# Bilinear weights in a PSUM bank of their own, and one reduction over the four corners in place of two adds

## What was changed

The weights `wt` move from SBUF to a PSUM bank. Five 128-pixel blocks no longer find room in the PSUM banks that are left, so the last half chunk of each row is turned after the four full ones, through the first quarter of the same bank once ScalarE has copied it; the products of the four full chunks and of the rest are split accordingly, with two more semaphores. The gathered entries are laid tap first, group second, and a single `tensor_reduce` sums the four corners straight into `srow` in place of two `tensor_tensor` adds. Some semaphores of the setup are merged.

```diff
-        wt = sb("wt", [P, ROWS, GK, 4])
...
-        ptl_ = ctx.enter_context(nc.psum_tensor("ptl", [P, 4, W], F32))
-        ptl = ptl_[0:C, 0:2, :]
+        wtb = ctx.enter_context(nc.psum_tensor("wtb", [P, 512], F32))
+        wt = wtb[:, 0:ROWS * GK * 4].rearrange("p (r k q) -> p r k q", r=ROWS, q=4)
...
-                                gat[r][:, k, :], None, table[b][0:NENT * ENTRY].rearrange("(n e) -> n e", e=ENTRY),
+                                gat[r][:, k % K9 * G + k // K9, :], None, table[b][0:NENT * ENTRY].rearrange("(n e) -> n e", e=ENTRY),
...
+                        act.wait_ge(turned_full, v + 1)
+                        act.wait_ge(rows_used, v + 1)
+                        nc.scalar.activation(stt[r % 2][:, 0:4, 1:W + 1], pt[:], ACT.Copy).then_inc(full_ready, 1)
+                        yield 3 * r + 3
                         act.wait_ge(turned, v + 3)
-                        act.wait_ge(rows_used, v + 1)
-                        nc.scalar.activation(stt[r % 2][:, 0:4, 1:W + 1], pt[:], ACT.Copy)
-                        nc.scalar.activation(stt[r % 2][0:C, 4, 1:W + 1], ptl[:, r % 2, :], ACT.Copy)\
+                        nc.scalar.activation(stt[r % 2][0:C, 4, 1:W + 1], pt[0:C, 0, :], ACT.Copy)\
                             .then_inc(st_ready, 1)
...
+                def turn_rest(r):
+                    nc.tensor.transpose(pt[0:C, 0, :], srow[r % 2][:, (MCH - 1) * P:KC], M["ident"])\
+                        .then_inc(turned, 1)
...
                         else:
-                            products(own, 1, r % 2)
+                            products(own, 1, r % 2, full)
+                            turn_rest(r)
                             yield 3 * r + 4
                             pe.wait_ge(pair_added, 2 * n + own + 2)
-                            products(other, 3, r % 2, start=True).then_inc(rows_used, 1)
+                            products(other, 3, r % 2, full, start=True)
+                            pe.wait_ge(st_ready, v + 1)
+                            products(own, 1, r % 2, rest)
+                            products(other, 3, r % 2, rest).then_inc(rows_used, 1)
...
                     tt(g4, g4, wb, ALU.mult).then_inc(weighted, 1)
                     yield 3 * r + 1
-                    dve.wait_ge(weighted, 2 * v + 1)
+                    dve.wait_ge(weighted, v + 1)
                     if give:
                         give_weights(v, r)
-                    tt(gat[r][:, :, 0:2 * CG], gat[r][:, :, 0:2 * CG], gat[r][:, :, 2 * CG:], ALU.add)\
-                        .then_inc(weighted, 1)
                     yield 3 * r + 2
-                    dve.wait_ge(weighted, 2 * v + 2)
                     dve.wait_ge(turned, v + 1)
-                    dst = srow[r % 2][:].rearrange("p (k g c) -> p g k c", g=G, c=CG)
-                    src = gat[r][:].rearrange("p (g k) e -> p g k e", g=G)
-                    tt(dst, src[:, :, :, 0:CG], src[:, :, :, CG:2 * CG], ALU.add).then_inc(summed, 1)
+                    nc.vector.tensor_reduce(srow[r % 2][:].rearrange("p (s c) -> p s c", c=CG),
+                                            gat[r][:].rearrange("p s (q c) -> p s c q", q=4), AX.X, ALU.add)\
+                        .then_inc(summed, 1)
```

More of the change, by code:

```diff
@@ L285, in build @@
         pt = ctx.enter_context(nc.psum_tensor("pt", [P, 4, W], F32))
-        ptl_ = ctx.enter_context(nc.psum_tensor("ptl", [P, 4, W], F32))
-        ptl = ptl_[0:C, 0:2, :]
+        wtb = ctx.enter_context(nc.psum_tensor("wtb", [P, 512], F32))
+        wt = wtb[:, 0:ROWS * GK * 4].rearrange("p (r k q) -> p r k q", r=ROWS, q=4)
         acc = [ctx.enter_context(nc.psum_tensor(f"acc{i}", [P, 512], F32)) for i in range(2)]
-        banks = [a[:] for a in (*PB, *acc)] + [a[:].rearrange("p a w -> p (a w)") for a in (pt, ptl_)]
-        loaded, zeroed, composed, biases, wk_ready = sems("loaded", "zeroed", "composed", "biases", "wk_ready")
+        banks = [a[:] for a in (*PB, *acc)] + [pt[:].rearrange("p a w -> p (a w)"), wtb[:]]
+        loaded, composed, wk_ready = sems("loaded", "composed", "wk_ready")
         (xb_in,) = sems("xb_in")
-        N_LOAD = 11
+        N_LOAD, N_ZERO = 11, 4
         with nc.Block() as block:
@@ L308, in _ @@
                 for t in (wk, zero, stt[0], stt[1]):
-                    nc.gpsimd.memset(t[:], 0.0).then_inc(zeroed, 1)
-                pool.wait_ge(zeroed, 4)
+                    nc.gpsimd.memset(t[:], 0.0).then_inc(wk_ready, 1)
+                pool.wait_ge(wk_ready, N_ZERO)
             @block.vector
@@ L318, in _ @@
                 nc.vector.tensor_copy(cw0[:, 8:12, :], PB[1][:, 0:256])
-                dve.wait_ge(biases, 1)
+                dve.wait_ge(composed, 2)
                 nc.vector.tensor_copy(b0, PB[2][:, 0:1])
@@ L342, in _ @@
                                           stop=(m == MCH - 1))
-                mm.then_inc(biases, 1)
+                mm.then_inc(composed, 1)
         (met,) = sems("met")
@@ L362, in build @@
             "weighted", "summed", "turned", "st_ready", "rows_used", "pair_done", "pair_added", "xr_in", "x2_out")
+        turned_full, full_ready = sems("turned_full", "full_ready")
         padded_c, entries_zeroed = sems("padded_c", "entries_zeroed")
@@ L441, in _ @@
                                 .then_inc(wk_ready, 1)
-                pool.wait_ge(wk_ready, MCH * K9)
+                pool.wait_ge(wk_ready, N_ZERO + MCH * K9)
                 def step(n, b):
@@ L1070, in close, with turn_full, products @@
                         mm(banks[2 * u + 1], M["wf"], ym[u]).then_inc(c_o_p, 1)
-                def turn(v, r):
+                def turn_full(v, r):
                     pe.wait_ge(summed, v + ROWS + 1)
[L1077 to L1083, removed]
+                    for m in range(MCH - 1):
+                        ins = nc.tensor.transpose(pt[:, m, :], srow[r % 2][:, m * P:(m + 1) * P], M["ident"])
+                    ins.then_inc(turned_full, 1)
+                def turn_rest(r):
+                    nc.tensor.transpose(pt[0:C, 0, :], srow[r % 2][:, (MCH - 1) * P:KC], M["ident"])\
+                        .then_inc(turned, 1)
+                def products(a, block_at, s, chunks, start=False):
+                    for m in chunks:
+                        kk = P if m < MCH - 1 else C
                         for dx in range(3):
@@ L1095, in step @@
                     first = isinstance(i, int) and i == 0
+                    full, rest = range(MCH - 1), (MCH - 1,)
                     for r in range(ROWS):
@@ L1099, in step @@
                         yield 3 * r + 2
-                        turn(v, r)
+                        turn_full(v, r)
                         yield 3 * r + 3
-                        pe.wait_ge(st_ready, v + 1)
+                        pe.wait_ge(full_ready, v + 1)
                         if r % 2 == 0:
-                            last = nothing(other) if first and r == 0 else products(other, 0, r % 2)
+                            opening = first and r == 0
+                            if not opening:
+                                products(other, 0, r % 2, full)
+                            turn_rest(r)
+                            products(own, 2, r % 2, full, start=opening)
+                            yield 3 * r + 4
+                            pe.wait_ge(st_ready, v + 1)
+                            last = nothing(other) if opening else products(other, 0, r % 2, rest)
                             last.then_inc(pair_done, 1)
-                            yield 3 * r + 4
-                            products(own, 2, r % 2, start=first and r == 0).then_inc(rows_used, 1)
-                        else:
-                            products(own, 1, r % 2)
+                            products(own, 2, r % 2, rest).then_inc(rows_used, 1)
+                        else:
+                            products(own, 1, r % 2, full)
+                            turn_rest(r)
                             yield 3 * r + 4
                             pe.wait_ge(pair_added, 2 * n + own + 2)
-                            products(other, 3, r % 2, start=True).then_inc(rows_used, 1)
+                            products(other, 3, r % 2, full, start=True)
+                            pe.wait_ge(st_ready, v + 1)
+                            products(own, 1, r % 2, rest)
+                            products(other, 3, r % 2, rest).then_inc(rows_used, 1)
                     if isinstance(n, int) and n == STEPS - 1:
@@ L1117, in start @@
                 def start():
-                    pe.wait_ge(wk_ready, MCH * K9)
+                    pe.wait_ge(wk_ready, N_ZERO + MCH * K9)
                     nothing(1, start=True)
@@ L1358, in xy, with groups @@
                         return a[:].rearrange("p r (k c) -> p r k c", c=2)[:, :, :, c]
+                    def groups(a):
+                        return a.rearrange("p r (g k) -> p r g k", g=G)
                     dve.wait_ge(off_in, 16 * n + 16)
@@ L1373, in indices @@
```

(3 more changed lines are left out.)

## The computation

```python
wa = (x1 - x) * (y1 - y)
wb = (x1 - x) * (y - y0)
wc = (x - x0) * (y1 - y)
wd = (x - x0) * (y - y0)
...
out = wa[..., None] * gather(y0i, x0i) + wb[..., None] * gather(y1i, x0i) \
    + wc[..., None] * gather(y0i, x1i) + wd[..., None] * gather(y1i, x1i)
...
sampled = _bilinear_sample(xi, loc)
s = sampled.reshape(B, H, W, K * K * Cg)
s = _conv_same(s, dw_w[g], dw_b[g], groups=Kin)
s = _conv_same(s, pw_w[g], pw_b[g])
```

## Where the time went without the edit

| | |
|---|---|
| time, median of 3 | 13376.6 us |
| span of the profiled execution | 13375.1 us |
| POOL busy | 9661.0 us (72%) |
| POOL gathers, L451, x9216 | 9636.5 us, mean 1046 ns; idle before them 3010.1 us, of it 2804.4 us issue |
| first and last gather start | 242.7 us, 12686.7 us |
| POOL gathers waiting for DVE | 202.1 us for the indices (L1382, 2 times), 3.7 us for the sums (L1418, 12 times) |
| PE busy | 8114.2 us (61%) |
| DVE busy | 4255.4 us (32%) |
| ACT busy | 1677.8 us (13%) |
| DVE L1406, weighting multiply, x512 | mean 2557 ns |
| DVE L1411, first corner add, x512 | mean 1351 ns |
| DVE L1418, second corner add, x512 | mean 759 ns |
| DVE idle before L1382 until gathers landed | 7107.6 us |
| chain that ended last | POOL 71%, issue 22%, PE 3%, others 1% or less each |

### Profiler output for the unedited kernel

The page is one execution under the profiler, slowest core; times in us unless marked ns, Lnnn a source line. Parts: engine busy times, 40 slices in busy tenths (PEclk is TensorE's granted clock), DMA queues, the critical chain, the costliest instruction groups (busy, mean ns, idle before and its releaser), DMA issues.

```text
span 13375.1 us, 136898 instructions
## 1 busy us (share of the span) xinstructions
PE 8114.2 (61%) x46082; PEld 6501.7 (49%) x46082; DVE 4255.4 (32%) x6850; ACT 1677.8 (13%) x3045; POOL 9661.0 (72%) x9269
## 2 busy tenths in 40 slices
PE   5666667666467765554457665654456675655487
PEld 3444445444456644444346654444446654444473
DVE  3233333333233332232233333232233333233233
ACT  1001101011010112110010011210000011210015
POOL 2777777777777777777777777777777777777700
PEclk7787778777678777776678777777678787777688
DMA  3333434334233422332233422332224422332164
GB/s 103 92 84 102 115 83 120 103 91 117 66 118 132 136 61 72 102 92 57 59 98 132 158 62 66 93 102 66 53 74 134 159 86 59 85 109 76 50 239 127
DMA packets 1033598, 1315.00 MB, mean 98 GB/s; under 512 B 186529, under 2 KB 831329, under 8 KB 1015969
## 3 DMA queue, kind: packets, MB, share of 16 engines
q0 software_dynamic: 294912, 604.57, 17.3%
q1 hardware_dynamic: 661664, 657.15, 15.0%
q10 hardware_dynamic: 76800, 50.34, 1.2%
HBM read 1082.07 MB, written 292.16 MB: 103 GB/s over the span
## 4 chain that ended last, share of the span: by engine, by line
POOL 71%; issue 22%; PE 3%; DMA 1%; DVE 1%; ACT 0%; SPq 0%; POOLq 0%; DVEq 0%; ACTq 0%; PEld 0%; PEldq 0%
POOL gat L451 71%; PE stage L982 2%; PE stage L885 1%; DMA table<-room 0%; PE acc L885 0%; DMA room<-b_d 0%; POOLq L449 0%; PE pt L885 0%; PE ptl L885 0%; PE stage L937 0%; POOLq L447 0%; POOLq L457 0%; DMA room<-x 0%; ACT room L776 0%; PE acc L1085 0%
## 5 line engine op out<-in xcount | busy, mean ns | idle before, releaser
L451 POOL DMA_INDIRECT gat<-table,idx x9216 | 9636.5, 1046 | 3010.1 <-issue 2804.4
L1085 PE MATMUL acc<-stt,wk 128*128 128x128 f32 (+1 forms) x30600 | 4502.0, 311 | 315.6 <-ACT stt L863 315.6
L1085 PEld LDWEIGHTS acc<-stt,wk 128*128 128x128 f32 (+1 forms) x30600 | 4259.1, 221 | 744.1 <-ACT stt L863 445.2
L1078 PE MATMUL pt<-mat,srow 128*128 128x128 f32 x2048 | 524.3, 405 | 3993.4 <-DVE srow L1418 3992.8
L1078 PEld LDWEIGHTS pt<-mat,srow 128*128 128x128 f32 x2048 | 342.4, 203 | 4193.4 <-DVE srow L1418 4167.2
L1382 DVE COPY idx<-idxn 128x18 uint32<-128x18 uint32 x512 | 98.1, 192 | 7115.7 <-DMA gat<-table,idx 7107.6
L885 PE MATMUL stage<-room,mat 128*128 128x512 f32 (+1 forms) x1696 | 1037.3, 745 | 574.2 <-DVE room L1291 124.4
L1406 DVE TENSOR_TENSOR gat<-gat,wt 128x2304 f32<-128x2304 f32 x512 | 1309.0, 2557 | 76.5 <-DMA gat<-table,idx 75.8
L862 ACT ACTIVATE stt<-pt 128x512 f32<-128x512 f32 x512 | 305.6, 597 | 7527.7 <-PE ptl L1079 7399.5
L982 PE MATMUL stage<-room 128*128 128x128 f32 x7680 | 892.4, 278 | 20.8 <-DMA room<-toep 18.7
L982 PEld LDWEIGHTS stage<-room 128*128 128x128 f32 x7680 | 877.2, 194 | 31.0 <-issue 22.3
(11 more groups left out here) (180 smaller groups left out, 4031.3 us busy)
## 6 DMA issues: line engine op xcount, KB each, us to landing
gat<-table,idx POOLq DMA_INDIRECT x9216
room<-toep SPq DMA_DIRECT2D x64, 1792.0 KB, 18.4
room<-toep SPq DMA_DIRECT2D x64, 1280.0 KB, 11.3
table<-room SPq DMA_DIRECT2D x128, 512.0 KB
room<-toep SPq DMA_DIRECT2D x64, 768.0 KB, 5.0
toep<-in_taps SPq DMA_DIRECT2D x128, 224.0 KB
toep<-in_taps SPq DMA_DIRECT2D x128, 160.0 KB
room<-in_x SPq DMA_DIRECT2D x4, 4096.0 KB, 15.2
```

The costliest lines, as they stand in the source:

```text
L451: nc.gpsimd.indirect_dma_start(gat[r][:, k, :], None, table[b][0:NENT * ENTRY].rearrange("(n e) -> n e", e=ENTRY), bass.IndirectOffsetOnAx ...
L1078: nc.tensor.transpose(pt[:, m, :], srow[r % 2][:, m * P:(m + 1) * P], M["ident"])
L1085: ins = nc.tensor.matmul(acc[a][:, 0:W], wk[0:kk, m, dx, block_at * C:block_at * C + P], stt[s][0:kk, m, dx:dx + W], start=start and m == ...
```

## A guess before measuring

The prediction took GpSimd's gathers as the bound, with 936 us of delay from VectorE's two-operand SBUF reads, of which about 70 us would stay: 13376.6 - 865 = 12512 us, range 12460 to 12610.

## Measured

The edit saved 6.6% of the run time.

The changed kernel took 12491.24 us (median of 4 runs, 12486.59 to 12492.33), the kernel before 13376.99 us beside it. The ratio is 0.9338, 95% interval 0.9324 to 0.9351: 6.6% faster, 886 us. The forecast was 12512 us.

What follows compares the result with a forecast made beforehand.

Steps and rivals of the forecast that it cites:

- GpSimd sets the time: Where the change acts, GpSimd's 9216 gathers, busy 9636.5 us with 2804.4 us of issue gaps, were said to bound the kernel.
- The multiply holds one gather a row: Weighting multiply on VectorE, reading two SBUF operands: costs 1.3 to 2.0 us a row; with weights in PSUM, no delay.
- A tensor_reduce with one SBUF operand holds nothing: Corner sum on VectorE: a reduce of one SBUF operand leaves the gather beneath it at 0.94 us.
- The adds cost 0.25 to 0.5 us a row: Corner adds on VectorE, reading two SBUF operands: they delay gathers by 0.25 to 0.5 us a row.
- About 70 us of delay stay: Gather delay left after the change, from the depthwise and closing stages and the index arithmetic: about 70 us.
- The reduce runs at the multiply's pace: Corner sum on VectorE: 2304 elements reduced in 2.5 us replace adds of 1.35 + 0.76 us, about 0.4 us more a row.
- PE's extra handover: PE gets one more handover a row, covered by slack: three rows' gathers lie between a row's sum and its tile's reuse.
- The strongest rival: Any long SBUF read holds gathers: multiply keeps its delay, reduce costs about 1.2 us a row more, near 13950 us; slower 0.02.

## Looking back

### Why the prediction was right

The main cause of the measured 886 us: gathers on GpSimd set the time from 243 us to 688 us before the end, and the operations of VectorE that weight and sum a row's samples, which held the gathers while both operands came from SBUF, no longer read two operands from there. The gathers' busy time fell by 888.6 us (9636.5 to 8747.9 us) and the span by 890.3 us, with the undisturbed gather at 944 ns in both. Of the 936 us of delay before, counted gather by gather, 729 us lay under the weighting multiply, 150 us under the first corner add and 5 us under the second; after the change no gather was delayed under the multiply or the reduce.

- Forecast: GpSimd sets the time, and any delay taken out of a gather comes off the end. Right: in kernels that have only a part of the change, the time followed the gathers' busy time again. With the weights in PSUM and the two adds kept the gathers were busy 8959.9 us, 647 us less than with the weights in SBUF and the two adds (9607.0), and the kernel's time was 641 us less (12706.1 against 13346.7 us).
- Forecast: The multiply holds one gather a row, by 1.3 to 2.0 us; with one operand in PSUM it does not. Right. With only the weights moved to PSUM the kernel took 0.9523 of the time before, by far the larger part. With the weights put back into SBUF and the reduce kept it took 0.9881. The multiply lasted 2.55 us in both, so it is not its length that counts, nor the work it does, but where the second operand comes from. The average hold was 1.38 us a row by the busy times and 1.43 us in the trace of the kernel before, near the low end of 1.3 to 2.0.
- Forecast: A tensor_reduce with one SBUF operand holds nothing. Right: 1574 gathers started under reduces of 4.1 us, and none took more than 0.96 us.
- Forecast: The adds cost 0.25 to 0.5 us a row. Right: by the gathers' busy times 0.30 us with the weights in SBUF ((9607.0 - 9452.0) / 512) and 0.41 us with them in PSUM ((8959.9 - 8747.9) / 512). The two parts alone save 647 and 155 us of the gathers' time, 802 us; both together save 859 us. The traces show the reason. A gather held by the multiply ends 0.82 us behind it and the next starts 0.30 us later, which leaves 0.38 us of the first add: with weights in SBUF and two adds half of the gathers under the first add took 1.192 to 1.197 us. With the weights in PSUM nothing ties the gathers to the add: half of them took 1.20 to 1.41 us, one in twenty over 1.86 us, and the add's mean hold rose from 0.29 to 0.40 us.
- Forecast: About 70 us of delay stay. A little too high: 48 us stayed, and these 22 us are about the distance between the forecast of 12512 us and the measured 12491 us. In the kernel before, 53 us lay outside the row's sums.
- Forecast: The reduce runs at the multiply's pace, 2.5 us, so VectorE gains 0.4 us a row. This term was mis-sized: the reduce took 4.07 us, so VectorE became busier by about 2.0 us a row, 1023 us in all. With neighbouring elements summed in place of the four corners, 128 bytes apart, it took 2.54 us. The miss cost next to nothing: in that kernel the gathers were busy 8745.0 us against 8747.9 us, since VectorE waits for gathers over 5000 us and a row's sum is needed only three rows' gathers later.
- Forecast: PE's extra handover is hidden. Right: with the order of turns and products, the layout and the semaphores as all that was left of the change, the ratio was 1.0004 (0.9994 to 1.0013).

The strongest rival, that any long SBUF read holds the gathers, would have left the multiply's delay in place and made the reduce the dearest hold of all. The reduce reads 2304 elements of SBUF in 4.1 us and three gathers run under it unheld. The rival's price was added up wrongly besides: 512 rows at 1.2 us over 13376.6 us make 13991 us and not 13950.

The Trainium skill, in its page "SBUF — State Buffer", section "Who interferes with whom", says that an instruction of VectorE with two SBUF inputs contends with a GpSimd instruction that reads SBUF, one with a single SBUF input outside the two-port modes does not, and tensor_reduce on trn2 never does. The traces agree: 2.24 us against 0.94 us for the gather under the same multiply, and 0.94 us under the reduce. That the gather is held because it reads its indices from SBUF would fit this rule, but no run here had a gather without them.

For the reduce's stride the same page of the Trainium skill, section "Door 1: The DMA port swizzle (why `[64,N]` ≈ `[32,N]`)", speaks of 16-byte lines of SBUF and a penalty for each access that crosses to a new one. The 4065 ns at a distance of 128 bytes against 2540 ns for neighbours agree in direction; distances between them were not run.

### What to carry to other kernels

Where GpSimd's gathers set the time, compare their mean with their median, if the median is also about the least: the difference times their number is what other engines cost them, here 936 us of 13376. Then look in the timeline at what VectorE runs under the long ones; if it reads two SBUF tiles, moving the small one to PSUM, or turning an add of two parts into a reduce of one, frees the gathers even if VectorE itself gets slower, as long as it has slack. And a reduce over elements that lie far apart should be priced from a run: here it cost 1.6 times that over neighbours, which would have mattered had VectorE been the limit.

### What the runs showed of the hardware that was not expected

The hold is lopsided. With the weights in SBUF and the reduce kept, a gather that had started 0.12 us before the multiply kept its 0.94 us, and the multiply kept its 2.54 us. Over all 512 rows of the kernel before, the multiply took between 2544 and 2615 ns, though it mostly began while a gather ran. But VectorE does wait for a gather near the gather's start. In the kernel before, the 92 copies of a row's indices that began between 40 ns ahead of a gather's start and 20 ns behind it took 188 to 247 ns, where the others took 176 ns in the median, and every one of the 92 ended 205 to 210 ns behind the gather's start. The multiply follows such a copy, and so it often starts just 0.12 us behind a gather's start, as it did behind the gather above.

The Trainium skill, in its page "SBUF — State Buffer", section "SBUF: two separate sides", says that whichever of the two starts first keeps the shared port for its whole instruction and the other blocks fully. Behind a gather VectorE waited here by up to 0.07 us and not for the gather's 0.94 us, and the measurement decides.

A gather held by the multiply or an add still had the greater part of its own work to do: it ended 0.82 us after the VectorE operation did, of the 0.94 us that an undisturbed one takes. So such a hold costs what is left of the VectorE instruction when the next gather starts, less about 0.12 us. The multiply of 2.55 us cost 1.38 us a row, and both adds, 2.1 us long together, 0.30 to 0.41 us, nearly all of it the first add's: the second follows within 0.04 us, when the gather just released is under way, and held one in 12 rows of 512. Short instructions are not harmless in themselves: in the changed kernel eight tensor_scalar operations of the group norm's shift, of some 0.6 us each and without a pause between them, made one gather last 2.96 us.

The strided reduce's rate: (4065 - 2540) / 2304 = 0.66 ns more for each element read, at 128 bytes between the elements of a sum in place of 4.
